# A router term folded into the key product, doubled row tails, and constant matmuls in a routing gap

**Profile.** One profiled execution on the slowest core, in us unless ns is written; L12 is line 12 of the kernel. 1 busy time (PEld: TensorE's weight loads), 2 busy tenths in 40 slices (PEclk: granted clock), 3 DMA queues, 4 the chain that ended last, 5 costly groups with the idle time before them and its releaser, 6 DMA issues.

```text
span 403.4 us, 8676 instructions
## 1 busy us (share of the span) xinstructions
PE 356.1 (88%) x2988; PEld 317.1 (79%) x2988; DVE 186.7 (46%) x605; ACT 163.3 (40%) x411; POOL 147.9 (37%) x140
## 2 busy tenths in 40 slices
PE   5799999999999999973029999999999999999970
PEld 5799866777677677662019999999999999999960
DVE  0446583538547745955714334344443433343110
ACT  0150343444645556524515344443544443443320
POOL 2011191001460540775500443434444444443451
PEclk9999999999999999985557999999999999999995
DMA  6955992000011111111198738394757657422231
GB/s 209 268 185 161 357 343 57 2 2 2 22 62 41 32 52 41 52 52 41 60 186 252 157 62 190 38 205 60 149 124 139 133 109 154 65 27 22 23 32 18
DMA packets 37153, 42.19 MB, mean 105 GB/s; under 512 B 9571, under 2 KB 31171, under 8 KB 37123
## 3 DMA queue, kind: packets, MB, share of 16 engines
q1 hardware_dynamic: 26271, 32.55, 28.3%
q0 software_dynamic: 8640, 8.06, 13.3%
q10 hardware_dynamic: 2212, 1.19, 1.3%
HBM read 26.56 MB, written 15.22 MB: 104 GB/s over the span
## 4 chain that ended last, share of the span: by engine, by line
PE 86%; DMA 5%; issue 2%; DVE 2%; POOL 2%; ACT 1%; SPq 0%; POOLq 0%; DVEq 0%; ACTq 0%
PE bank L1190 20%; PE trio L1200 16%; PE bank L1014 8%; PE bank L1047 8%; PE trio L1190 7%; PE bank L1066 6%; PE bank L1092 5%; PE trio L1081 5%; PE bank L1106 4%; PE bank L1172 3%; PE bank L1060 3%; DMA hold<-xT 2%; PE bank L1108 2%; DMA zin<-slots 2%; PE trio L1024 1%
## 5 line engine op out<-in xcount | busy, mean ns | idle before, releaser
L486 POOL DMA_INDIRECT out<-hold,si x48 | 76.6, 1596 | 119.1 <-ACT hold L647 100.8
L1200 PE MATMUL trio<-w_s,hold 128*120 128x192 f32 x384 | 65.1, 326 | 0.7 <-DVE hold L967 0.7
L1200 PEld LDWEIGHTS trio<-w_s,hold 128*120 128x120 f32 x384 | 62.7, 183 | 1.0 <-DVE hold L967 1.0
L967 DVE TENSOR_TENSOR hold<-hold,trio 128x360 f32<-128x360 f32 x32 | 16.9, 527 | 72.5 <-PE trio L1190 72.5
L640 ACT ACTIVATE hold<-bank 128x360 f32<-128x360 f32 x64 | 30.2, 472 | 37.8 <-PE bank L1190 36.5
L1014 PE MATMUL bank<-wT_s,hold 128*128 128x192 f32 x216 | 38.2, 336 | 7.1 <-DMA hold<-xT 7.1
L1014 PEld LDWEIGHTS bank<-wT_s,hold 128*128 128x128 f32 x216 | 36.3, 196 | 8.0 <-issue 5.0
L647 ACT ACTIVATE hold<-trio,wslot 120x192 f32<-120x192 f32 x48 | 20.2, 421 | 55.0 <-PE trio L1200 53.4
L459 POOL DMA_INDIRECT slots<-zrow,slot_at x36 | 36.5, 1014 | 12.1 <-issue 9.5
L774 DVE TENSOR_TENSOR ed<-trio,decay 72x864 f32<-72x864 f32 x32 | 33.7, 1053 | 6.6 <-PE trio L1081 6.4
L1190 PE MATMUL bank<-zA_hi,wA_hi 128*128 128x360 f32 x96 | 35.3, 368 | 1.2 <-DVE zB L937 1.2
(11 more groups left out here) (139 smaller groups left out, 662.7 us busy)
## 6 DMA issues: line engine op xcount, KB each, us to landing
hold<-xT SPq DMA_DIRECT2D x18, 384.0 KB, 3.1
slots<-zin SPq DMA_DIRECT2D x1, 4728.0 KB, 16.5
zin<-slots SPq DMA_DIRECT2D x8, 554.1 KB, 6.3
wA<-w13T SPq DMA_DIRECT2D x8, 512.0 KB, 4.3
wB<-w13T SPq DMA_DIRECT2D x16, 256.0 KB, 5.2
w_s<-w2T SPq DMA_DIRECT2D x8, 384.0 KB, 3.8
zin<-slots SPq DMA_DIRECT2D x8, 180.0 KB, 6.8
out<-h SPq DMA_DIRECT2D x3, 384.0 KB, 2.8
```

The costliest lines, as they stand in the source:

```text
L486: pool.indirect_dma_start(out=out, in_=yo[u][:, j, :], in_offset=None, out_offset=bass.IndirectOffsetOnAxis(ap=si[u][:, j:j + 1], axis=0), ...
L967: dve.tensor_tensor(act_h[:, m, sh * MOV:(sh + 1) * MOV], silu_g[s % 2], ps_u[s % 2][:, 0:MOV], ALU.mult).then_inc(a_ready, 1)
L1200: mm = pe.matmul(ps_y[j % 2][0:SP_, 0:D], act_h[:, c, j * SP_:(j + 1) * SP_], w2_s[u][:, c, :], start=(c == 0), stop=(c == HC - 1))
```

**Starting point.**

| what | before |
|---|---|
| time, median of 3 runs | 405.5 us (403.68 to 410.62) |
| time of the profiled execution | 405.4 us |
| its span | 403.4 us |
| mean granted clock of TensorE | 0.941 |
| TensorE busy | 356.1 us (88%) |
| VectorE / ScalarE / GpSimd busy | 186.7 / 163.3 / 147.9 us |
| wait of the first expert's transposes (L1172) for the rows | 17.1 us, once |

**Task.**

```python
h = patches(x) @ W.T + b                         # 2304 tokens of 192
xn = layernorm(h)
q, k, v = silu(xn @ Wq), silu(xn @ Wk), silu(xn @ Wv)    # 12 heads of 16, 36 tokens an image
gate = sigmoid(xn @ Wg1 @ Wg2)
out = ((q @ k.T * decay) @ v) * gate
h = h + layernorm(out @ Wo, ln_w, ln_b)
xf = layernorm(h)
probs = softmax(xf @ gate_w.T)                   # 8 experts
top_p, top_i = top_k(probs, 2)
w = top_p / sum(top_p)
pos = rank of each choice among those of its expert      # capacity 720
buf[expert, pos] = xf                            # scatter
z = 2 * buf * rsqrt(mean((2 * buf) ** 2) + eps) * norm_w
y = buf + (silu(g) * u) @ w2.T                   # g, u = split(z @ w13.T), hidden 512
out = h + sum over the two choices of w * y
```

**Patch.** Three parts. The router's centred weights `gw_c` are now made ahead of the attention by six small products on TensorE, and stand as eight more columns in the weights of the key product (first half), so that one product gives keys and the first term; ScalarE copies the eight rows under the attention's output in `gos`, where an identity in `wo_x` carries them into the logits. The two products of `xnT` with `gw_c` for each tile are gone, and the output product is 209 columns wide. Second, a scattered row carries its last 64 values twice (261 numbers, before 197), so a load of rows is contiguous; it comes in two halves of three rows per partition, each with a semaphore of its own, and the scatters of tile 16 have one of their own too. GpSimd's root for the last pair comes ahead of both scatters of tile 15, not between them. Third, TensorE multiplies a constant tile at several places around the last routing (`stay_warm`); nothing reads the products.

```diff
-ROW = Z_AT + D
-ZROW = ROW + TAIL
+ROW = Z_AT + D + TAIL
...
-        wkg_s = sb("wkg_s", [HALF, 2, D + G])
+        wkg_s = sb("wkg_s", [HALF, 2, D + E + G])
-        wo_x = sb("wo_x", [HALF, 2, WIDE])
+        wo_x = sb("wo_x", [HALF + E, 2, PSW])
-        gw_c = sb("gw_c", [HALF, 2, E])
+        gw_c = wkg_s[:, :, HALF:HALF + E]
...
 # SyncE: load_rows
-                sp.dma_start(zin[u][0:SP_, :, 0:ROW], mine).then_inc(rows_in[u], 16)
-                sp.dma_start(zin[u][0:SP_, :, ROW:ZROW], mine[:, :, Z_AT + P:ROW]).then_inc(rows_in[u], 16)
+                for i in range(2):
+                    js = slice(i * (SJ // 2), (i + 1) * (SJ // 2))
+                    sp.dma_start(zin[u][0:SP_, js, :], mine[:, js, :]).then_inc(rows_in[u][i], 16)
...
-            sp.wait_ge(slots_out, 16 * 2 * NT)
+            sp.wait_ge(late_out, 16 * 2)
+            sp.wait_ge(slots_out, 16 * 2 * (NT - 1))
...
 # GpSimd
             root_out(NPAIR - 1)
             scatter(14)
-            scatter(15, (0,))
             root_h(NPAIR - 1)
-            scatter(15, (1,))
+            scatter(15)
             scatter(16)
             scatter(17)
...
 # ScalarE: before the blocks, key_out, normed
+            act.wait_ge(gw_done, 1)
+            act.activation(gw_c, ps_ring[1][0:HALF, 0:2 * E].rearrange("p (f e) -> p f e", f=2),
+                           ACT.Copy).then_inc(gw_ready, 1)
...
+                if f == 0:
+                    act.activation(gos[HALF:HALF + E, 0, c * CHUNK:(c + 1) * CHUNK], src[HALF:HALF + E, 0:CHUNK],
+                                   ACT.Copy).then_inc(aside_ready, 1)
...
-                    act.activation(zrow[:, t, Z_AT:ROW], h[:, t, :], ACT.Identity, scale=rs[:, t, 1:2],
+                    act.activation(zrow[:, t, Z_AT:Z_AT + D], h[:, t, :], ACT.Identity, scale=rs[:, t, 1:2],
+                                   bias=nb[:, t:t + 1])
+                    act.activation(zrow[:, t, Z_AT + D:ROW], h[:, t, P:D], ACT.Identity, scale=rs[:, t, 1:2],
                                    bias=nb[:, t:t + 1]).then_inc(z_ready, 1)
...
 # TensorE: project_out
-                for f in range(2):
-                    pe.matmul(ps_w[t % 2][:, 0:WIDE], gos[:, f, mine], wo_x[:, f, :], start=(f == 0), stop=(f == 1))
-                for f in range(2):
-                    mm = pe.matmul(ps_w[t % 2][:, WIDE:PSW], xnT[:, f, mine], gw_c[:, f, :], start=(f == 0), stop=(f == 1))
-                mm.then_inc(wo_done, 1)
+                pe.matmul(ps_w[t % 2], gos[:, 0, mine], wo_x[:, 0, :], start=True, stop=False)
+                pe.matmul(ps_w[t % 2], gos[0:HALF, 1, mine], wo_x[0:HALF, 1, :], start=False,
+                          stop=True).then_inc(wo_done, 1)
...
+            for f in range(2):
+                pe.matmul(ps_ring[1][0:HALF, f * E:(f + 1) * E], ident[0:HALF, 0:HALF], gw_s[:, f, :], start=True, stop=False)
+                for k in range(2):
+                    mm = pe.matmul(ps_ring[1][0:HALF, f * E:(f + 1) * E], share[:, :], gw_s[:, k, :], start=False, stop=(k == 1))
+            mm.then_inc(gw_done, 1)
...
+            def stay_warm(bank_, count):
+                for i in range(count):
+                    pe.matmul(bank_[:, :], ones_h[:, :], warm[:, :], start=True, stop=True)
...
+                if n >= NBLK - 2:
+                    pe.wait_ge(ring_taken, ORDER[("v", NBLK - 1)] + n - (NBLK - 2))
+                    stay_warm(ps_ring[(ORDER[("v", NBLK - 1)] + 1) % 2], 5 if n == NBLK - 1 else 2)
                 attention(n)
             project_out(NT - 2)
             project_out(NT - 1)
             ranks(4)
             ranks(5)
 
+            pe.wait_ge(slot_ready, NB)
+            stay_warm(ps_y[1], 12)
+            pe.wait_ge(late_out, 16 * 2)
+            stay_warm(ps_y[1], 14)
+            pe.wait_ge(slots_out, 16 * 2 * (NT - 1))
+            stay_warm(ps_y[1], 12)
...
             turn_rows(0, 0, 0)
+            stay_warm(ps_y[1], 4)
             hidden(0, 0, 0, 1)
             turn_rows(0, 0, 1)
```

More of the change, by code:

```diff
@@ L146, in build @@
         ones = sb("ones", [P, P])
+        share = sb("share", [HALF, HALF])
         ones_h = sb("ones_h", [P, P], BF16)
@@ L150, in build @@
         ahead = sb("ahead", [1, 1])
+        warm = sb("warm", [P, 512], BF16)
         hold0 = sb("hold0", [P, RING * KC * P])
@@ L173, in build @@
         vp = [sb(f"vp{w}", [BLK, 2 * PAIRS, 4 * HD]) for w in range(2)]
-        gos = sb("gos", [HALF, 2, NTOK])
+        gos = sb("gos", [HALF + E, 2, NTOK])
         ssq = sb("ssq", [P, 2, 2])
@@ L213, in build @@
         w2_s = [sb(f"w2_s{u}", [P, HC, D]) for u in range(2)]
-        zin = [sb(f"zin{u}", [P, SJ, ZROW]) for u in range(2)]
+        zin = [sb(f"zin{u}", [P, SJ, ROW]) for u in range(2)]
         zA_hi = sb("zA_hi", [P, CAP], F32R)
@@ L241, in build @@
         set_up = sem("set_up")
+        gw_done = sem("gw_done")
+        gw_ready = sem("gw_ready")
+        wox_clear = sem("wox_clear")
+        aside_ready = sem("aside_ready")
         vp_zero = sem("vp_zero")
@@ L290, in build @@
         w2_in = [sem(f"w2_in{u}") for u in range(2)]
-        rows_in = [sem(f"rows_in{u}") for u in range(2)]
+        rows_in = [[sem(f"rows_in{u}{i}") for i in range(2)] for u in range(2)]
+        late_out = sem("late_out")
+        warm_ready = sem("warm_ready")
         empty_step = sem("empty_step")
@@ L321, in col @@
             return cst[0:rows, _C[name]]
-        W_LOADS = 15
+        W_LOADS = 16
         SET_UP = 3
@@ L370, in _ @@
             sp.dma_start(slots[0:FILLED, :].rearrange("(p f j) d -> p f (j d)", p=P, f=FILLS),
-                         zin[0][:, :, :].rearrange("p j d -> p (j d)")[:, 0:SJ * ROW].unsqueeze(1)
+                         zin[0][:, :, :].rearrange("p j d -> p (j d)").unsqueeze(1)
                          .broadcast_to([P, FILLS, SJ * ROW])).then_inc(slots_clear, 16)
@@ L422, in _ @@
             pool.memset(mhalf[:, :], -0.5).then_inc(set_up, 1)
+            pool.memset(share[:, :], -1.0 / D).then_inc(wox_clear, 1)
+            pool.memset(wo_x[:, :, :], 0.0).then_inc(wox_clear, 1)
             pool.memset(zin[0][:, :, :], 0.0).then_inc(set_up, 1)
@@ L428, in _ @@
             pool.memset(ones_h[:, :], 1.0).then_inc(half_ones, 1)
+            pool.memset(warm[:, :], 1.0).then_inc(warm_ready, 1)
             pool.wait_ge(set_up, SET_UP)
@@ L440, in _ @@
             pool.tensor_copy(tri_h[:, :], col("tri")).then_inc(half_ones, 1)
+            pool.wait_ge(half_ones, 2)
+            pool.wait_ge(wox_clear, 2)
+            pool.tensor_copy(wo_x[HALF:HALF + E, 0, WIDE:PSW],
+                             cst[HALF:HALF + E, _C["ident"].start + HALF:_C["ident"].start + HALF + E]).then_inc(wox_clear, 1)
+            pool.wait_ge(wox_clear, 3)
             pool.tensor_copy(zrow[:, :, ID_AT:ID_AT + 1], col("ids").unsqueeze(2)).then_inc(id_ready, 1)
@@ L453, in root_h, with scatter @@
                                    ALU.pow).then_inc(rs_ready, 1)
-            def scatter(t, ks=(0, 1)):
+            def scatter(t):
                 pool.wait_ge(slot_ready, BATCH_OF[t] + 1)
                 pool.wait_ge(z_ready, t + 1)
-                for k in ks:
+                for k in range(2):
                     pool.indirect_dma_start(out=slots, in_=zrow[:, t, :], in_offset=None,
                                             out_offset=bass.IndirectOffsetOnAxis(ap=slot_at[:, t, k:k + 1], axis=0),
-                                            bounds_check=NSLOT - 1, oob_is_err=True).then_inc(slots_out, 16)
+                                            bounds_check=NSLOT - 1,
+                                            oob_is_err=True).then_inc(late_out if t == NT - 2 else slots_out, 16)
             pool.wait_ge(slots_clear, 16)
@@ L503, in _ @@
             act.dma_start(wq_s[:, :, :], wq.rearrange("(f p) d -> p f d", p=HALF)).then_inc(w_in, 16)
-            act.dma_start(wkg_s[:, :, :], wkg.rearrange("(f p) d -> p f d", p=HALF)).then_inc(w_in, 16)
+            wkg_v = wkg.rearrange("(f p) d -> p f d", p=HALF)
+            act.dma_start(wkg_s[:, :, 0:HALF], wkg_v[:, :, 0:HALF]).then_inc(w_in, 16)
+            act.dma_start(wkg_s[:, :, HALF + E:D + E + G], wkg_v[:, :, HALF:D + G]).then_inc(w_in, 16)
             act.dma_start(wv_s[:, :, :], wv.rearrange("(f p) d -> p f d", p=HALF)).then_inc(w_in, 16)
@@ L732, in _ @@
             dve.tensor_tensor(sd[:, :], ve[:, :], rstd[:, :], ALU.mult)
+            dve.wait_ge(wox_clear, 2)
             for f in range(2):
@@ L739, in _ @@
             for f in range(2):
-                dve.tensor_scalar(wo_x[:, f, 0:D], wo_s[:, f, :], wo_m[:, f, 0:1], 0.5, ALU.subtract,
+                dve.tensor_scalar(wo_x[0:HALF, f, 0:D], wo_s[:, f, :], wo_m[:, f, 0:1], 0.5, ALU.subtract,
                                   ALU.mult).then_inc(wox_ready, 1)
@@ L746, in gate_weights @@
             def gate_weights(i):
-                dve.wait_ge(gate_sums, i + 1)
                 if i == 0:
+                    dve.wait_ge(gw_ready, 1)
```

(54 more changed lines are left out.)

**Estimate beforehand.** TensorE was taken to bound the kernel up to about 175 us and again in the experts behind the first. Gains of 13.6 us, less about 1 us, gave 393 us; predicted was 392 us, range 386 to 399 us.

**Outcome.** The kernel now needs 2.8% less time.

| | before | after |
|---|---|---|
| time, median | 404.75 us (403.68 to 410.62) | 393.59 us (393.50 to 393.79) |
| span of the profiled execution | 403.4 us | 391.5 us |
| mean granted clock of TensorE | 0.941 | 0.978 |
| TensorE's wait for the first rows | 17.1 us | 0.7 us |

The kernel became faster: the ratio of the times is 0.9723, with a 95% interval of 0.9706 to 0.9741, that is 11.2 us. The last line of the table is no gain of 16.4 us: constant products now fill most of that wait.

The account below looks back on a forecast made before the run.

Parts of the forecast that it names:

- the fold: Attention blocks: the router's first-term product and its weight loads disappear, 5.7 us net after about 1 us taken back.
- the load of the first rows: Before the first expert: rows arrive 6.05 us after issue; a contiguous half should take 3.1 us, 2.9 us gained.
- the clock in the last blocks: Last two blocks: constant matmuls fill TensorE's short waits; if the clock holds, the last two output products gain 1.5 us.
- the reordered root: Last scatters: root ahead of both scatters of tile 15 brings them forward, second normalised copy in same chain: 0.5 us.
- The price of the doubled tail: Scatters and slots: heavier scatters and a longer clearing of the slots cost about 1 us.
- 3 us gained: First expert: constant matmuls between last routing and first rows should bring the clock up before it, 3 us gained.
- The way named for the other side: Gap and experts: constant matmuls queue past the rows' arrival, clock stays half, experts throttled; 10 to 15 us back, about 407 us.

**Why the prediction was right, and where a step missed.**

Predicted were 392 us, in a range of 386 to 399 us, and faster by over 2% at 0.84; measured 393.59 us against 404.75 us. The main cause of the 11.2 us is less work on TensorE where it alone bounds the kernel: with the router's first term put back as separate products, the attention from the fourth to the last block took 111.06 us and not 104.69 us, and all in all the fold is worth 5.9 us, or 6.5 us with the last two tiles still at half clock. To these 6.5 us the load of the first rows adds 3.2 us, the clock in the last blocks 2.0 us, the first expert 1.3 us and the reordered root 0.3 us net; the second copy takes 1.1 us back in the attention.

- **The fold: 5.7 us net expected, with the last two tiles at half clock; 6.5 us measured in that state, 5.9 us at full clock.** Gain and price were both under-sized. Two products with their weight loads were read as 0.34 us per tile from the chain; the blocks became 6.37 us shorter over 16 tiles, 0.40 us per tile. At half clock the last two tiles gave 1.4 us (8.10 us before, 6.70 us with the fold and without the constant matmuls in the last blocks), at full clock 0.7 us. The set-up and the wider products were put at 1 us together; up to the fourth block alone the cost was 1.2 us, of which the six small products are 0.96 us and a wait of TensorE for ScalarE ahead of a second projection is 0.27 us.
- **The clock in the last blocks: 1.5 us expected, 1.95 us measured** by taking the seven constant matmuls away: the clock fell to 0.50 before 175 us and the stretch from the last block's energy product to the last output products took 6.70 us instead of 4.75 us. The clock of the kernel before fell there in the same way, during a wait of 1.7 us that followed one of 0.4 us.
- **The load of the first rows: 2.9 us expected, 3.2 us measured, and partly by luck.** The first transpose starts 3.96 us after the last scatter has landed, before it was 7.18 us. The forecast set the 6.05 us of the last of the two old loads against 3.1 us, the time of a load of input of much the same size. A half took 3.8 to 3.9 us (2.2 us gained, not 2.9 us); the rest is the 0.95 us in which SyncE issued the first old load ahead of the second, which the forecast left out. The Trainium skill ("DMA: Bandwidth & Descriptors", Specifications) puts the smallest transfer for full rate at 512 B; the trace agrees in direction: the extra load of 256 B pieces that the kernel before had is gone, and the stretch is shorter. How much of it is that load and how much the split into halves was not separated.
- **The reordered root, less the second copy in the same chain: 0.5 us expected, 0.34 us measured.** The last routing and scatters took 16.80 us before and 16.46 us after; kernels with the same code there took 16.45 to 16.90 us, so the size is uncertain. With rows and loads put back it took 15.77 us. By that the second copy cost about 0.7 us and the reordered root gave about 1.0 us; this is worked out, not isolated.
- **The price of the doubled tail: 1 us expected, for heavier scatters and longer clearing; 1.1 us measured, but elsewhere.** The size came out by luck. A scatter's instruction took 1.01 us in both kernels, and the clearing of the slots landed after 19.6 us instead of 16.5 us, which no stage shows. What cost time is the second copy of 64 columns on ScalarE: it lies ahead of the tanh of the routing, VectorE waits for that, and TensorE for VectorE. With rows and loads put back the attention from the fourth to the last block took 103.56 us, against 104.69 us.
- **The step that failed: "3 us gained" by bringing the clock up before the first expert.** The clock did come up, and the constant matmuls did not hold the first transposes back (TensorE still waited 0.7 us for the rows). But the forecast stopped at the first wait. With the rows 3.2 us sooner and the products at full clock, the first expert reached the point where ScalarE needs the second expert's weights 2.4 us before they landed, and TensorE stood still for 1.0 us. The stage, from the first transpose to the first output products, took 14.01 us before and 12.69 us after: 1.32 us shorter, not 3 us. Without the constant matmuls around the gap the kernel took 393.69 us, no slower; with the weights issued ahead of the second expert's rows it took 392.49 us (the stage 11.36 us, 2.65 us shorter than before the change), and with both changes 394.66 us. So the same matmuls are worth 0.5 us of the stage with late weights (some 1.1 us if the clock had risen as late as in the other pair) and 2.45 us with early ones. That agrees with the Trainium skill ("DMA: Bandwidth & Descriptors", Queues, rings and completion order), by which each DMA engine takes the descriptors of one issuer in the order of its ring.

The time came out near the forecast because the terms missed in both directions. They added up to 12.6 us: 1.3 us too little for the fold and the clock in the last blocks, 0.3 us too little for the load, 1.7 us too much for the first expert, and 0.3 us too much for the root and the tail together. That leaves 12.2 us, and the two profiled spans differ by 11.9 us. The forecast's own sum gives 392.9 us from the 405.5 us that it started from; for the 0.9 us between that and its 392 us it names no term. The way named for the other side, constant matmuls queueing past the arrival of the rows, did not happen.

**What to carry to other kernels.**

Where one engine is busy for all of a stage, a small product with its own weight load is worth folding into one that runs anyway; read the gain from the distance between blocks (0.40 us a tile here), not from the product's own share of the chain (0.34 us). When a stage is made to start sooner, look at the next thing that its engines will ask for, and at what was issued ahead of it in the same queue: here swapping two loads decided how much of the gain of 42 constant matmuls arrived (0.5 us of the stage, or 2.45 us). And cost a second copy by what stands behind it in its engine's program, not by that engine's load.

**What was not expected of the hardware.**

- The clock fell after short waits. With separate router products it was still 1.00 in the stretch in which TensorE stopped for the weights, and 0.53 in the next, after an idle time of 2.29 us; idle times at the same place of 1.0 us in the kernel after, and of 1.4 us in the one without constant matmuls in the last blocks, left it at 1.00. In the last blocks of the kernel before it fell during a wait of 1.7 us.
- How long TensorE works after a pause before the clock is up differs from profile to profile. After the first transpose of rows it was still at 0.50 for 5.9 us in the kernel without constant matmuls around the gap, for 7.2 us in the one that also had the weights early, and for 7.6 us in the kernel before, with the same work. The Trainium skill ("TensorE: Matmul & The Clock Gate", What's actually happening) says that the number of slow matmuls at a start varies between runs of one kernel; these traces, of three kernels with the same work there, agree. A gain that rests on it is that uncertain: between the first two, 1.3 us more at half clock made the stage 0.65 us longer.
- On ScalarE a copy of 128x64 was recorded with 0.43 us and one of 128x192 with 0.54 us: a third of the columns takes four fifths of the time.
